# Local attention in a hybrid stack: new order of a slot, values by tokens, no square roots on ScalarE

### What does this kernel compute?

```python
# stage B, one layer (x has 2 x 1024 tokens)
q, k = l2norm(q) * qs, l2norm(k) * ksc          # q, k, v = x @ Wqkv by heads
q, k = rotary(q), rotary(k)
sim = einsum('bhwie,bhwje->bhwij', bq, bk2) * 8  # a window and the one before it: 32 x 64
attn = softmax(where(mask, -max, sim))
x = einsum('bhwij,bhwje->bhwie', attn, bv2) @ Wo  # added to x
x = x + (a * gelu(gate)) @ W2                     # a, gate = layernorm(x) @ W1
```

### Which lines change?

Stage B gets a new order in the slot on every engine. TensorE: q projection, output projection of the tile before, last feed-forward piece of the slot before, k and v projections, transposes of q and k, scores, values, feed-forward, and eight new 128x128 transposes (`ot`). The value products now have 32x32 probabilities as weights and 32x64 values as the moving tile, so their result lies by tokens in two banks; ScalarE copies it to a new buffer `b_ot`, TensorE turns it back, and ScalarE copies it to `b_o`. Four pairs of PSUM banks go round among ten users (`take_pair`). The sums and the reciprocal of the softmax move into the next slot; GpSimd still divides ahead of VectorE's transposes, now between its two sets of sine products.

Square roots with reciprocals become Ln and Exp(-0.5 x) on ScalarE, in all layer norms, in the l2 norms, and in the recurrence (stage C), and the function tables are named: one table serves Exp, Ln, Square and copies, and Gelu has its own. The logits are scaled by 2^18 more, which makes up for the scaled squares of the norms of q and k. GpSimd's copies that stage input tiles become DMAs.

```diff
-            nc.scalar.activation(k.ln.sd[c], bank(k, 2 * c + 1), ACT.Sqrt, bias=k.eps).then_inc(s.ln_sd, 1)
+            nc.scalar.activation(k.ln.sd[c], bank(k, 2 * c + 1), ACT.Ln, bias=k.eps).then_inc(s.ln_own, 1)
+            act.wait_ge(s.ln_own, a.n * 4 + b * NCH + (c + 1))
+            nc.scalar.activation(k.ln.sd[c], k.ln.sd[c], ACT.Exp, scale=-0.5).then_inc(s.ln_sd, 1)
...
-            nc.vector.reciprocal(k.ln.sd[c], k.ln.sd[c]).then_inc(s.ln_own, 1)
-            dve.wait_ge(s.ln_own, it + 1)
...
+PAIR_USERS = ("q", "wo", "k", "v", "tq", "tk", "s", "pv", "f", "ot")
...
-                  q=e, k=e + 2, v=4 - e, tq=6 - e, tk=e, f=e + 2, pv=4 - e, s=e, wo=e + 2, f2=e + 3)
+                  **{name: (e + 2 * n) % 8 for n, name in enumerate(PAIR_USERS)}, f2=e + 3)
...
+def take_pair(pe, k, t, name):
+
+    at = PAIR_USERS.index(name)
+    for back in (4, 8, 12, 16):
+        n = at - back
+        user = t if n >= 0 else before_slot(t)
+        if user.i >= FIRST_SLOT and uses(user, PAIR_USERS[n % len(PAIR_USERS)]):
+            bank_read(pe, k, user, PAIR_USERS[n % len(PAIR_USERS)])
+            return
...
+def stage_tile(sp, k, w):
+
+    s = k.s
+    if w.later:
+        need(sp, k, s.f_y, w.layer * 4 + (w.at // 4 - 3))
+    xs = k.b.xs[w.at % 2]
+    sp.dma_start(xs[0:64, :], k.b.y[0:64, w.cols]).then_inc(s.t_xs, 16)
+    sp.dma_start(xs[64:128, :], k.b.y[64:128, w.cols.start - 1:w.cols.stop - 1]).then_inc(s.t_xs, 16)
...
 def pool_slot(pool, k, t):
     nc, s = k.nc, k.s
-    if t.z is not None:
-        need(pool, k, s.t_rec, t.z.n * 3 + 3)
-        for h, pr in enumerate(halves(k.b.p)):
-            nc.gpsimd.tensor_tensor(pr, pr, wide(k.b.st[:, 32 + 8 * h:40 + 8 * h], 64), ALU.mult).then_inc(s.t_sc, 1)
-    if t.kind == "A" and t.group is not None:
-        need(pool, k, s.t_y, t.n)
-        need(pool, k, s.f_norm, t.group.n * 3)
-        lo = t.group.lo
-        nc.gpsimd.tensor_copy(k.f.x[:, :], k.b.y[:, lo - 1:lo - 1 + CH]).then_inc(s.f_st, 1)
-        need(pool, k, s.f_st, t.group.n * 2 + 1)
-        nc.gpsimd.tensor_copy(k.f.x[0:64, :], k.b.y[0:64, lo:lo + CH]).then_inc(s.f_st, 1)
-    if t.kind == "C" and t.group is not None:
-        f = ffn_cols(k)
-        if t.group.first:
-            need(pool, k, s.w_ffn, (t.layer + 1) * 16)
-        need(pool, k, s.f_h, t.group.n * 4 + 1)
-        if not t.group.first:
-            need(pool, k, s.f_up, t.group.n * 6)
-        nc.gpsimd.tensor_scalar(k.f.xn[:, :], k.f.xc[:, :], f.g, f.b, ALU.mult, ALU.add).then_inc(s.f_xn, 1)
-    if t.x is not None:
-        need(pool, k, s.sc_tab, t.x.layer * 8 + min(t.x.at + 1, 8))
-        for i in range(2):
-            need(pool, k, s.t_copy, t.x.n * 6 + (2 * i + 1))
-            need(pool, k, s.t_rot, t.x.n * 6 + (i - 5))
+    for i in range(2):
+        if i == 1 and t.z is not None:
+            need(pool, k, s.t_rec, t.z.n * 3 + 3)
+            for h, pr in enumerate(halves(k.b.p)):
+                nc.gpsimd.tensor_tensor(pr, pr, wide(k.b.st[:, 32 + 8 * h:40 + 8 * h], 64), ALU.mult).then_inc(s.t_scaled, 1)
...
-    if t.w is not None:
-        stage_tile(pool, k, t.w)
...
+    if uses(t, "wo"):
+        take_pair(pe, k, t, "wo")
+    if t.done is not None:
+        if t.done.first:
+            need(pe, k, s.w_o, (t.done.layer + 1) * 16)
+        need(pe, k, s.t_o, t.n * 2)
+        for a8 in range(PAIRS):
+            m = nc.tensor.matmul(bank(k, t.wo, cols=128), k.b.wo[:, 128 * a8:128 * a8 + 128],
+                                 k.b.o[:, 128 * a8:128 * a8 + 128], start=(a8 == 0), stop=(a8 == PAIRS - 1))
+        m.then_inc(s.t_out, 1)
...
+    if x is not None:
+        project("k", 1)
+        project("v", 2)
...
+    if z is not None:
+        take_pair(pe, k, t, "pv")
+        need(pe, k, s.t_pt, (z.n + 1) * 2)
+        need(pe, k, *previous_values(k, z))
+        for head in range(2 * PAIRS):
+            a8, r = head // 2, head % 2
+            pt = k.b.pt[:, 512 * (a8 // 4):512 * (a8 // 4) + 512].rearrange("p (r a c q) -> p r a c q", r=2, a=4, c=2)
+            for c in range(2):
+                v = k.b.vp[z.at % 2] if c == 0 else k.b.v[z.at % 4]
+                for j in range(4):
+                    rows = slice(32 * j, 32 * j + 32)
+                    m = nc.tensor.matmul(k.ps[rows, BANK * t.pv + 64 * head:BANK * t.pv + 64 * head + 64],
+                                         pt[rows, r, a8 % 4, c, :], v[rows, 64 * head:64 * head + 64],
+                                         start=(c == 0), stop=(c == 1))
+        m.then_inc(s.t_pv, 1)
...
-        need(pe, k, *previous_values(k, z))
+        take_pair(pe, k, t, "ot")
+        need(pe, k, s.t_o, z.n * 2 + 1)
...
-            for r in range(2):
-                for c in range(2):
-                    v = k.b.vp[z.at % 2] if c == 0 else k.b.v[z.at % 4]
-                    for j in range(4):
-                        rows = slice(32 * j, 32 * j + 32)
-                        m = nc.tensor.matmul(
-                            k.ps[64 * r:64 * r + 64, BANK * (t.pv + j) + 32 * a8:BANK * (t.pv + j) + 32 * a8 + 32],
-                            v[rows, 128 * a8 + 64 * r:128 * a8 + 64 * r + 64], pt[rows, r, a8 % 4, c, :],
-                            start=(c == 0), stop=(c == 1))
-        m.then_inc(s.t_pv, 1)
...
+            m = nc.tensor.transpose(k.ps[:, BANK * t.ot + 128 * a8:BANK * t.ot + 128 * a8 + 128],
+                                    k.b.ot[:, 128 * a8:128 * a8 + 128], k.m.ident)
+        m.then_inc(s.t_out, 1)
...
+        if i == 0 and p.kind == "C" and p.group is not None:
+            gelu(act, k, p, 2, t.f2)
+            table(k, LN_EXP)
...
-        need(act, k, s.t_cos, x.n * 4 + 4)
-        need(act, k, s.t_rot, x.n * 6 - 2)
-        nc.scalar.activation(k.b.sd[:, :], k.b.ss[:, :], ACT.Sqrt).then_inc(s.t_copy, 1)
+        need(act, k, s.t_cos, x.n * 5 + 5)
+        need(act, k, s.t_rot, x.n * 4)
+        nc.scalar.activation(k.b.sd[:, :], k.b.ss[:, :], ACT.Ln, scale=SQUARE_SCALE).then_inc(s.t_copy, 1)
+        need(act, k, s.t_copy, x.n * 7 + 6)
+        nc.scalar.activation(k.b.inv[:, :], k.b.sd[:, :], ACT.Exp, scale=-0.5).then_inc(s.t_copy, 1)
+    if z is not None:
+        need(act, k, s.t_pv, z.n + 1)
+        need(act, k, s.t_out, z.n * 2)
+        nc.scalar.copy(k.b.ot[:, :], bank(k, t.pv, 2)).then_inc(s.t_o, 1)
...
-        need(act, k, s.t_wo, z.n)
-        nc.scalar.copy(k.b.o[:, :].rearrange("p (a j q) -> p j a q", a=PAIRS, j=4),
-                       bank(k, t.pv, 4).rearrange("p (j n) -> p j n", j=4)[:, :, 0:256].rearrange("p j (a q) -> p j a q", q=32)
-                       ).then_inc(s.t_o, 1)
-    if g is not None and t.kind == "C":
-        gelu(act, k, t, 2, t.f2)
+        need(act, k, s.t_out, z.n * 2 + 1)
+        nc.scalar.copy(k.b.o[:, :], bank(k, t.ot, 2)).then_inc(s.t_o, 1)
...
+    if g is not None and t.kind == "C":
+        table(k, GELU)
+        for c in range(2):
+            gelu(act, k, t, c, t.f + c)
...
     if z is not None:
+        for h, pr in enumerate(halves(k.b.p)):
+            need(dve, k, s.t_heads, z.n * 5 + (h + 4))
+            if h == 0:
+                need(dve, k, s.t_rec, z.n * 3)
+            nc.vector.tensor_reduce(k.b.st[:, 16 + 8 * h:24 + 8 * h], pr, AX.X, ALU.add).then_inc(s.t_rec, 1)
+        need(dve, k, s.t_rec, z.n * 3 + 2)
+        nc.vector.reciprocal(k.b.st[:, 32:48], k.b.st[:, 16:32]).then_inc(s.t_rec, 1)
+    if t.done is not None:
+        need(dve, k, s.t_out, t.n * 2)
+        nc.vector.tensor_tensor(k.b.y[:, t.done.cols], bank(k, t.wo, cols=128), k.b.y[:, t.done.cols], ALU.add).then_inc(s.t_y, 1)
...
+    if x is not None:
+        cosine(1)
+    if z is not None:
+        need(dve, k, s.t_pv, z.n)
         for h in range(2):
             half = slice(512 * h, 512 * h + 512)
-            need(dve, k, s.t_sc, z.n * 2 + h + 1)
+            need(dve, k, s.t_scaled, z.n * 2 + h + 1)
             nc.vector.transpose(k.b.pt[:, half], k.b.p[:, half]).then_inc(s.t_pt, 1)
...
-        nc.vector.tensor_scalar(k.b.inv[:, :], k.b.sd[:, :], 1e-12, None, ALU.max).then_inc(s.t_rot, 1)
-        need(dve, k, s.t_rot, x.n * 6 + 3)
-        nc.vector.reciprocal(k.b.inv[:, :], k.b.inv[:, :]).then_inc(s.t_rot, 1)
...
-    if y is not None:
-        for h, pr in enumerate(halves(k.b.p)):
-            need(dve, k, s.t_heads, y.n * 5 + (h + 4))
-            nc.vector.tensor_reduce(k.b.st[:, 16 + 8 * h:24 + 8 * h], pr, AX.X, ALU.add).then_inc(s.t_rec, 1)
-        need(dve, k, s.t_rec, y.n * 3 + 2)
-        nc.vector.reciprocal(k.b.st[:, 32:48], k.b.st[:, 16:32]).then_inc(s.t_rec, 1)
```

More of the change, by code:

```diff
@@ L308, in hold, with table @@
     eng.sem_inc(k.gates[eng.engine], 1)
+LN_EXP, EXP_TANH, GELU = "natural_log_exp_and_others", "exp_and_others", "gelu_and_others"
+def table(k, name):
+    k.nc.scalar.preload_act_table_set(name)
 def follow(eng, k, after):
@@ L440, in before_slot, with uses @@
     return slot(t.i - 1, t.layer, t.l, t.last)
-def spare_bank_read(eng, k, t):
-    s, p = k.s, before_slot(t)
```

(143 more changed lines are left out.)

206 lines of the change are left out of this document (77 added, 129 removed).

### What did one profiled run look like?

One profiled execution on the slowest core, in us unless ns is written; L12 is line 12 of the kernel. 1 busy time (PEld: TensorE's weight loads), 2 busy tenths in 40 slices (PEclk: granted clock), 3 DMA queues, 4 the chain that ended last, 5 costly groups with the idle time before them and its releaser, 6 DMA issues.

```text
span 9103.4 us, 232053 instructions
## 1 busy us (share of the span) xinstructions
PE 7004.0 (77%) x98208; PEld 4314.5 (47%) x98208; DVE 5273.5 (58%) x6596; ACT 3497.1 (38%) x4729; POOL 2960.1 (33%) x2408
## 2 busy tenths in 40 slices
PE   7868888888886657887888888667766688887876
PEld 2235555555553215555555555455544344444434
DVE  7967777777774447777777777232223254344541
ACT  6845555555553005555555555100001122332221
POOL 0046565665652226665656555000000000000000
PEclk8878888888887768888888888555556777777776
DMA  0011110110100000101111010000000000000001
GB/s 14 1 35 30 31 33 28 33 35 29 35 28 25 0 18 25 35 28 35 33 28 35 26 33 28 5 0 0 0 0 20 31 1 1 1 0 0 0 10 41
DMA packets 46817, 180.46 MB, mean 20 GB/s; under 512 B 9744, under 2 KB 10000, under 8 KB 43536
## 3 DMA queue, kind: packets, MB, share of 16 engines
q1 hardware_dynamic: 45840, 166.30, 5.9%
HBM read 64.56 MB, written 1.05 MB: 7 GB/s over the span
## 4 chain that ended last, share of the span: by engine, by line
PE 40%; DVE 7%; issue 7%; ACT 7%; DMA 1%; POOL 1%; DVEq 0%; ACTq 0%; POOLq 0%; SPq 0%
PE ps L716 4%; PE ps L1359 4%; PE ps L1642 3%; PE ps L750 3%; PE ps L1672 3%; PE ps L629 2%; PE ps L664 2%; ACT b_sq L776 2%; PE ps L1691 1%; PE ps L2027 1%; PE ps L742 1%; PE ps L2057 1%; DVE g_rec L1454 1%; PE ps L1309 1%; ACT b_kt L785 1%
## 5 line engine op out<-in xcount | busy, mean ns | idle before, releaser
L580 POOL TENSOR_TENSOR b_sp<-b_raw,b_tab 128x512 f32<-128x512 f32 x768 | 1421.3, 1882 | 159.7 <-ACT b_raw L774 119.7
L716 PE MATMUL ps<-b_pt,b_v 32*64 32x32 f32 x24576 | 698.9, 247 | 180.1 <-issue 179.7
L716 PE MATMUL ps<-b_pt,b_vp 32*64 32x32 f32 x24576 | 685.2, 254 | 186.3 <-issue 185.2
L888 DVE TENSOR_TENSOR b_a<-b_raw,b_tab 128x1024 f32<-128x1024 f32 x384 | 583.6, 1520 | 370.9 <-ACT b_raw L774 370.6
L716 PEld LDWEIGHTS ps<-b_pt,b_vp 32*64 32x64 f32 x24576 | 628.5, 158 | 345.9 <-issue 344.1
L555 POOL TENSOR_TENSOR b_p<-b_p,b_st 128x512 f32<-128x512 f32 x384 | 418.2, 1110 | 1074.9 <-DVE b_st L949 977.9
L988 POOL COPY g_ws<-g_w 128x384 f32 x16 | 8.1, 509 | 2285.6 <-DVE resid L1473 2284.1
L716 PEld LDWEIGHTS ps<-b_pt,b_v 32*64 32x64 f32 x24576 | 650.8, 165 | 181.4 <-issue 181.0
L1733 ACT ACTIVATE g_pr<-ps 128x512 f32<-128x512 f32 x704 | 366.6, 601 | 838.5 <-PE ps L1672 770.6
L664 PE MATMUL ps<-b_kt,b_qt 64*32 64x64 f32 x24576 | 320.2, 243 | 440.6 <-ACT b_kt L788 366.5
L774 ACT COPY b_raw<-ps 128x1024 f32<-128x1024 f32 x384 | 389.8, 1015 | 638.2 <-PE ps L629 636.5
(11 more groups left out here) (335 smaller groups left out, 14740.8 us busy)
## 6 DMA issues: line engine op xcount, KB each, us to landing
b_vp<-b_v SPq DMA_DIRECT2D x192, 384.0 KB, 3.5
b_vp<-b_v SPq DMA_DIRECT2D x192, 128.0 KB, 3.4
m_w<-in_wexp SPq DMA_DIRECT2D x32, 578.0 KB, 4.5
b_wqkv<-in_watt SPq DMA_DIRECT2D x12, 1536.0 KB, 6.8
b_wf<-in_wffn SPq DMA_DIRECT2D x12, 537.5 KB, 4.3
b_wo<-in_watt SPq DMA_DIRECT2D x12, 512.0 KB, 4.6
b_rot<-in_rot SPq DMA_DIRECT2D x2, 1024.0 KB, 5.1
c_gather<-in_gather SPq DMA_DIRECT2D x1, 2048.0 KB, 10.6
```

Source lines behind the costliest of these rows:

```text
L580: m = nc.gpsimd.tensor_tensor(out[:, :, c, :], raw[:, :, 1 - c, :], sin, ALU.mult)
L716: m = nc.tensor.matmul(k.ps[64 * r:64 * r + 64, BANK * (t.pv + j) + 32 * a8:BANK * (t.pv + j) + 32 * a8 + 32], v[rows, 128 * a8 + 64 * r:1 ...
L888: nc.vector.tensor_tensor(out, src, cos, ALU.mult).then_inc(s.t_cos, 1)
```

### How long did it take before?

| | before |
|---|---|
| median of 3 runs | 9113.79 us |
| profiled execution | 9105.22 us, span 9103.4 us |
| TensorE busy | 7004.0 us, 77% |
| weight loads | 4314.5 us, 47% |
| VectorE busy | 5273.5 us, 58% |
| ScalarE busy | 3497.1 us, 38% |
| GpSimd busy | 2960.1 us, 33% |
| mean granted TensorE clock | 0.765 |

### What was predicted before the run?

TensorE's in-order chain was taken to bound a stage B slot. 0.6 us less a slot (115 us), about 90 us from layer norms and about 10 us from the recurrence made 215 us together: 8900 us, range 8650 to 9160.

### Did it help?

Change in run time: +1.4%.

The changed kernel takes 9238.81 us, the median of 4 runs (9234.76 to 9250.35), against 9110.76 us before (9100.87 to 9116.95, 4 runs). The ratio is 1.0143, with a 95% interval from 1.013 to 1.0156: slower, where 8900 us was predicted.

A forecast was written before the change was run, and what follows sets the result against it.

The forecast's parts named there:

- TensorE's own chain bounds a slot: Stage B: TensorE, eight tenths busy and working in order, sets the time of each 23.8 us slot.
- The table loads and staging copies are worth little in stage B: Stage B: two 1.28 us table loads a slot leave ScalarE, staging copies leave GpSimd; TensorE seldom waits for either.
- The transposes cost 1.0 us in a slot: Stage B: eight added 128x128 transposes cost TensorE 1.0 us in each slot.
- no slower, perhaps half a us faster: Stage B value products: with weights of 32 columns they should be no slower, perhaps half a us faster.
- The new order frees time: Stage B: output and down projections no longer stand between values and next tile, fewer bank waits; sum 0.6 us less a slot.
- The way to the other side: Stage B: back-to-back scores and values lengthen pauses over 1 us a slot if instructions run dry; about 9250 us; slower 0.18.
- The norms give about 100 us: Layer norms: 32 reciprocals (107 us) become Exp, half hidden, about 90 us less; recurrence loses four more, about 10 us.

### Why was the prediction wrong?

The cause of the outcome: in the changed order TensorE goes from the scores straight into the values, and the values' stretch of the slot grows from 5.7 to 7.5 us. This and the turning of the values (1.1 us) cost more than the cheaper norms and the better form of the value products give. Four parts were measured, each against the kernel it differs from.

| Part | Measured | us |
|---|---|---|
| all outside stage B, in the main the norms without reciprocals | traces, two stages B against the whole span | -122 |
| value products with 32x32 weights and 64 columns moving, in the old order and not turned back | 8878.8 against 9100.4 | -222 |
| eight transposes that turn the values back | 9238.8 against 9104.8 without seven of them | +134 |
| new order: 9104.8 + 122 against 8878.8 | by difference, both without the turning | +348 |

The sum is +138 us; the kernels differ by 9238.8 - 9100.4 = 138 us, or by 128 us against the median of the first runs. By the last row's making the sum has to come out. That row holds all else that stage B got, and the one transpose and the second copy that were left in the kernel without the turning.

What the order does shows best in the values' stretch: the busy time of their records and the pauses inside them, in us per slot over both stages B. (A float32 matmul leaves two records in the trace; the values of a slot are 256 records, the scores 128.)

| Kernel | Between scores and values | Clock in stage B | Records | Pauses | Together |
|---|---|---|---|---|---|
| before | feed-forward | 0.82 | 3.8 | 1.9 | 5.7 |
| before, with the new form | feed-forward | 0.92 | 4.6 | 1.3 | 5.9 |
| changed | nothing | 0.91 | 5.2 | 2.3 | 7.5 |
| changed, 32 of 64 columns moved | nothing | 0.79 | 3.7 | 3.7 | 7.4 |
| changed, one transpose for eight | nothing | 0.91 | 5.3 | 2.3 | 7.6 |
| the same, feed-forward between | feed-forward | 0.93 | 4.6 | 1.5 | 6.1 |
| the same, feed-forward ahead of the scores | nothing | 0.95 | 4.6 | 2.9 | 7.5 |
| changed, feed-forward between | feed-forward | 0.89 | 4.7 | 1.4 | 6.1 |

The stretch takes 5.7 to 6.1 us with the feed-forward matmuls ahead of it and 7.4 to 7.6 us without, whatever the width of the tile and the clock. Shorter records are made up by longer pauses.

In stage B the kernel without the turning is 372 us longer than the old order with the new form (4803 against 4430 us), and the values' stretch is 322 us of it. A run took part of it back: with the feed-forward matmuls between scores and values the kernel without the turning took 8972.1 us in place of 9104.8 us. The values' stretch fell by 289 us, but only 133 us were left in the time, as the wait for the copy into `b_o` grew by 85 us and TensorE's other matmuls were busy for 95 us more. In the changed kernel as it is, with the turning, the same move made it slower, 9480.5 us: the turning then waited for its copy (232 us in place of 17), another wait came from the round of bank users, and the other matmuls took 229 us more.

So 133 us of the order's 348 were had back by a run. The remaining 215 us were not isolated. The trace of the kernel at 8972.1 us shows waits which the old order has not or has less of, from 900 to 5300 us (75 us for the copy into `b_o` against 21, 29 us for VectorE's addition, 21 us for Gelu, 39 us of pauses ahead of projections against 11), together some 130 us; that these are the cost is argued, not shown.

Point by point:

- **"TensorE's own chain bounds a slot": right.** Over both stages B every other engine got less busy (VectorE 3418 to 3355 us, ScalarE 2477 to 2266 us, GpSimd 2743 to 2293 us) and the slot got longer, and taking seven transposes out of TensorE's stream took 134 us off the kernel.
- **The table loads and staging copies are worth little in stage B: borne out, not isolated.** The loads in stage B went from more than two a slot to half of one, and no gain of stage B is to be seen beside the losses. That one table serves Ln and Exp is as the Trainium skill says ("ScalarE: Activation LUTs", section "Table sets: the hidden batching unit": Ln followed by Exp is one load), and the trace agrees, with one load for both. The Trainium skill's 1283 ns for a load (the same page, section "What ACT_TABLE_LOAD costs") are those of the trace; the drain of about 1380 ns that it adds to a switch is not seen there, as ScalarE stood idle for 0.8 us in all ahead of 42 loads, and behind the load at 2002.67 us of the kernel before the activation followed within 0.02 us.
- **The transposes cost 1.0 us in a slot: right in size.** They were busy for 1.1 us (44.1 us in 40 slots), and 0.7 us of it showed in the time.
- **The value products "no slower, perhaps half a us faster": wrong in its mechanism.** The records themselves got slower, from 15.0 to 17.8 ns in the old order and 21.2 ns in the new, 0.7 and 1.6 us in a slot. Yet the form alone made the kernel 222 us faster. The values' stretch took 37 us more over both stages B and TensorE's other matmuls 294 us less, at 0.92 of the clock in place of 0.82. The converse was run as well: the changed kernel with 32 of 64 columns moved took 290 us more. Its values' stretch took 31 us less and the other matmuls 354 us more, at 0.79 in place of 0.91. So the gain and the loss lie in everything else that TensorE did, and what changed there is the granted clock. No run sets the clock by itself. By start times a record of the wide form comes every 14.0 ns at the level of 2.4 GHz and every 26.7 ns at 1.2 GHz. With half of its columns it is 8.6 and 13.3 ns, and in the kernel before 10.5 and 15.3 ns. The Trainium skill bears on this in "TensorEngine Tiling (Array Packing)", section "Performance Considerations": a matmul of one column takes as long as one of 60. By that rule, which speaks of the latency of one matmul, the wide tile would cost next to nothing. The rate at which packed ones follow does not agree: twice the columns took 1.6 times as long at the full clock and twice as long at half of it.
- **The new order frees time: this is the step that failed.** The forecast had stage B 0.6 us shorter in each slot, 1.0 us of transposes included and up to half a us of faster value products counted, so that 1.1 to 1.6 us had to come from the order, and no row stood for them. It was argued from what no longer stands between the values and the next tile. TensorE hardly had to wait there (19 us in the whole trace before for the copy into `b_o`), so there was little to free. What the order did was to take the feed-forward matmuls out from between scores and values. The values' stretch grew by 1.8 us, and the slot by 1.3 us in place of shrinking by 0.6.
- **The way to the other side had the place right, and its number by luck.** It said that scores and values back to back let the pauses grow by more than 1 us in a slot beside 1.0 us of transposes, less 100 us for the norms, and named 9250 us. The time was 9239 us. But those terms come to some 9400 us (9114 + 192 x 2 - 100), not to 9250. And they were not what happened: the pauses grew by 0.6 us (from 365 to 444 us in the values and from 74 to 111 us in the scores, 116 us over 192 slots), the values' records by 1.4 us, and the form's gain of 222 us stood against it. It got too small a chance: the pauses in the middle of a run of short matmuls, 279 us in the trace before, were the sign of it.
- **The norms give about 100 us: right in size.** All outside stage B got 122 us shorter. The 32 reciprocals of 3.35 us on VectorE gave way to 32 Exp of 0.63 us on ScalarE, which is 87 us of it; the other 35 us were not taken apart, and no run had the norms alone.

What stays open is what the pauses are. They fall in the middle of long runs of short matmuls, without a wait on another engine, and the profile's instruction queue moved 12.5 MB in 763 packets, about 16 KB each. The trace of the changed kernel speaks for TensorE's stream of instructions running dry there. From 600 to 2700 us 304 of these packets start, none less than 3.1 us behind the one before and 95 in 100 at least 3.4 us. Between two of them TensorE starts 254 matmuls and weight loads (median). Scores and values of a slot are 768 of these, three packets' worth, which makes 10.2 us at 3.4 us each, an estimate from these numbers; they took 9.8 us. Of the pauses above 0.3 us in the values there, 129 of 183 us lie between packets less than 4 us apart. The queue does not say whose instructions it brings, and no run changed their number in this stretch, so this is argued and not shown.

### What carries over to other kernels?

Where one engine goes through its work in order and pauses inside runs of very short instructions, look at what stands between those runs before reordering. A few long matmuls between two such runs took 1.5 us in a slot off the second one here, more than the wait that the new order was to remove. Price too what the move makes others wait for: the same matmuls gave 133 us in the kernel without the turning and cost 242 us in the one with it. Do not price such a run by its records alone, as shorter records came back as longer pauses. When a packed matmul has a free choice of which operand moves, try the one that moves more columns; here it cost 0.7 us in a slot in the records and gave 222 us over the kernel through the clock, of which the turning that it needs took 134 us. A change of several parts deserves to be priced by part: this one carried two gains of 122 and 222 us under two losses of 134 and about 348 us.

### What was not expected of the hardware?

- Moving half as many columns made the kernel 290 us slower (9528.9 against 9238.8 us) and lowered the granted clock from 0.91 to 0.79 of full over the same stretch; moving twice as many in the kernel before, with half as wide weights, raised it from 0.82 to 0.92.
- Groups of four 32x32 tiles on the diagonal take one record every 14.0 ns at the full clock with 64 columns moving, and every 26.7 ns at half of it; with 32 columns it is 8.6 and 13.3 ns.
- With the scores no longer waiting for their keys, the pauses in the values grew to 470 us from 366 us (900 to 5300 us) at a clock of 0.95: time saved ahead of a long run of short matmuls came back as a pause inside it.
- The records and pauses of 256 short matmul records together took 7.4 to 7.6 us behind 128 others and 5.7 to 6.1 us behind longer matmuls, in eight kernels whose records took 3.7 to 5.3 us.
